# VectorE's per-batch steps split over four slots, and the output projection's bias added by TensorE

**Profiler page.** The page is one execution under the profiler, slowest core; times in us unless marked ns, Lnnn a source line. Parts: engine busy times, 40 slices in busy tenths (PEclk is TensorE's granted clock), DMA queues, the critical chain, the costliest instruction groups (busy, mean ns, idle before and its releaser), DMA issues.

```text
span 1030.0 us, 20586 instructions
## 1 busy us (share of the span) xinstructions
PE 873.4 (85%) x6004; PEld 355.4 (35%) x6004; DVE 790.8 (77%) x2361; ACT 685.2 (67%) x1012; POOL 782.6 (76%) x1243
## 2 busy tenths in 40 slices
PE   4479988898998979897989798989989897987875
PEld 2222223233433333242324232324333333354543
DVE  6676677888888877887888778888888882758855
ACT  0258867768586767675777667676868795833563
POOL 3998888888888878887888788888888852435444
PEclk9679999999899989898999899998999998998988
DMA  4354444365665655553546564646555656486992
GB/s 111 74 103 83 96 94 96 73 127 118 127 121 107 135 98 133 108 123 80 119 112 127 113 131 101 129 104 128 119 109 128 124 133 134 96 234 190 290 348 103
DMA packets 328027, 130.82 MB, mean 127 GB/s; under 512 B 280033, under 2 KB 323841, under 8 KB 327937
## 3 DMA queue, kind: packets, MB, share of 16 engines
q1 hardware_dynamic: 317152, 120.23, 52.6%
q10 hardware_dynamic: 10784, 9.58, 3.0%
HBM read 37.49 MB, written 25.17 MB: 61 GB/s over the span
## 4 chain that ended last, share of the span: by engine, by line
POOL 42%; issue 26%; DVE 13%; PE 10%; ACT 4%; SPq 2%; DMA 2%; POOLq 1%; DVEq 0%; ACTq 0%
POOL rn L513 16%; POOL xr L598 4%; POOL rstd L513 3%; POOL yrstd L513 3%; ACT res L683 2%; POOL value_acc L571 2%; POOL xrn L513 2%; PE f L1016 2%; PE coll_ps L882 1%; PE score L1117 1%; DMA xnT<-xn_parts 1%; POOL r L513 1%; PE f L908 1%; POOL yvar L519 1%; POOL v L527 1%
## 5 line engine op out<-in xcount | busy, mean ns | idle before, releaser
L683 ACT ACTIVATE res<-score 128x1024 f32<-128x1024 f32 x512 | 489.3, 1027 | 133.0 <-PE score L865 131.9
L513 POOL TENSOR_TENSOR rn<-sums,minus_half 128x32 f32<-128x32 f32 x64 | 362.1, 5658 | 6.3 <-DVE sums L1284 6.2
L882 PE MATMUL coll_ps<-res,vpad 128*32 128x512 f32 x2048 | 274.6, 609 | 0.0
L865 PE MATMUL score<-stack 64*128 64x512 f16 x1024 | 174.6, 393 | 37.6 <-ACT res L683 35.2
L865 PEld LDWEIGHTS score<-stack 64*128 64x128 f16 x1024 | 40.0, 94 | 218.4 <-ACT res L683 158.9
L908 PE MATMUL f<-wqk_hi,zT 128*128 128x512 f16 x256 | 91.9, 401 | 1.2 <-ACT gate_q L754 0.5
L908 PE MATMUL f<-wv_hi,zT 128*128 128x272 f16 x256 | 65.1, 316 | 20.7 <-DVE v_raw L1264 14.6
L519 POOL TENSOR_TENSOR yvar<-ymv,ln_eps 128x1 f32<-128x1 f32 x64 | 14.7, 230 | 85.3 <-DVE ymv L1354 85.3
L513 POOL TENSOR_TENSOR xrn<-xss,minus_half 128x1 f32<-128x1 f32 x64 | 42.1, 657 | 45.6 <-DVE xss L1383 45.6
L882 PEld LDWEIGHTS coll_ps<-res,vpad 128*32 128x32 f32 x2048 | 43.8, 109 | 78.9 <-issue 63.0
L971 PE MATMUL b<-wo,coll 128*128 128x256 f32 x248 | 69.9, 404 | 0.0
(11 more groups left out here) (188 smaller groups left out, 1793.9 us busy)
## 6 DMA issues: line engine op xcount, KB each, us to landing
xs<-in_L_attn_x_dram SPq DMA_DIRECT2D x64, 128.0 KB, 3.0
xr<-in_L_attn_x_dram SPq DMA_DIRECT2D x64, 128.0 KB, 2.3
x_scratch<-x SPq DMA_DIRECT2D x64, 128.0 KB, 2.1
combine_scratch<-combT SPq DMA_DIRECT2D x16, 512.0 KB, 3.5
out_dram<-res ACTq DMA_DIRECT2D x16, 512.0 KB, 5.4
stack<-x_scratch SPq DMA_DIRECT2D x8, 512.0 KB, 6.2
stack<-combine_scratch SPq DMA_DIRECT2D x8, 512.0 KB, 6.9
res<-x_scratch SPq DMA_DIRECT2D x8, 512.0 KB, 5.8
```

Source lines behind the costliest of these rows:

```text
L513: return nc.gpsimd.tensor_tensor(dst, src, minus_half[:, 0:n], ALU.pow)
L683: nc.scalar.activation(res[:, u, 2 * t:2 * t + 2, :], score_ps[t][:, :, :], ACT.Tanh, bias=-THRESH * SHARP / 2, scale=SHARP / 2).then_inc( ...
L865: last = nc.tensor.matmul(score_ps[t][:, odd, :], stack[rows, b % 2, 1, pair, k * P:(k + 1) * P], stack[rows, b % 2, 0, pair, :], start=Tr ...
L882: last = nc.tensor.matmul(coll_ps[32 * q:32 * q + 32, :], vpad[:, b % 2, k, pair, HD * odd:HD * odd + 2 * HD], res[:, 2 * (w // 2) + q // ...
```

**Starting point.**

- profiled execution, its span: 1031.85 us, 1030.0 us
- busy, share of the span: PE 85%, DVE 77%, POOL 76%, ACT 67%
- granted TensorE clock: 0.935 of full on average, 0.94 from 400 to 600 us
- TensorE's slots, between starts of the same weighted sum (503.98, 515.49, 526.91, 542.54, 557.13 us): 11.51 and 11.42 us, then 15.63 us (this one holds the end of VectorE's slot j == 3), then 14.59 us (this one holds `slot_inputs`, 2.78 us)
- `disp_es` on DVE, once a batch (526.51 to 528.71 us): 0.88 us for the two first parts, 1.41 us for the two rests
- `comb_parts` on DVE, once a batch (542.81 us): 0.68 and 1.22 us
- `xr<-xr,bo_all` on POOL, 64 times: 55.6 us, mean 868 ns
- chain that ended last: POOL 42%, issue 26%, DVE 13%, PE 10%

**Task.**

```python
# attention part, 16 heads of 16
x_norm = layernorm(x) * ln_w + ln_b
q, k = l2norm(heads(x_norm @ Wq)), l2norm(heads(x_norm @ Wk))
v = heads(x @ Wv)
res = sigmoid((q @ k.T - THRESH) * SHARP)
mod = res * (q @ gq)[..., :, None] * (k @ gk)[..., None, :]
attn = merge_heads(mod @ v) @ Wo + bo
x1 = layernorm(x + attn)
# soft mixture of experts, 16 experts of 16 slots
xn = layernorm(x1) * gamma + beta
logits = (l2norm(xn) * scale) @ l2norm(mu)          # 512 tokens x 256 slots in each batch
dispatch = softmax(logits, over the experts' axis as written)
combine = softmax(logits, over all 256 slots)
slot_in = dispatch.T @ xn
out = combine @ (gelu(slot_in @ w1 + b1) @ w2 + b2)
x = layernorm(x1 + out)
```

**Modification.**

- On VectorE, `normalise_dispatch` is cut in three. The reciprocals (`invert_sums`) and half `k = 0` stand at `j == 3` ahead of `normalise`, which waits for GpSimd's `rstd`; half `k = 1` stands at `j == 0` ahead of `first_norm`, which waits for GpSimd's `yrstd`. Before, all of it stood at the end of the slot `j == 3`.
- `split_combine` moves from the end of the slot `j == 0` to `j == 1`: part 0 ahead of `first_norm`, part 1 ahead of `normalise`.
- `clamp_squares`, which GpSimd's `rn` waits for, stands ahead of `column_max`.
- The bias `bo` is no longer added on GpSimd. VectorE makes a two-row float16 form of it once, and one more TensorE product (32 rows, 256 columns, float16) opens each chunk's projection. `y` waits for the load of `xr` and no longer for GpSimd. `bo` as loaded lies in `logitT`.

```diff
@@ gpsimd, slot
-                    c = s - 4
-                    if chunk_ok(c):
-                        if c == 0:
-                            pool.wait_ge(weight_loaded, 16 * WEIGHTS)
-                        pool.wait_ge(xr_loaded[c % 2], times(i, 16 * (c // 2 + 1), 16 * LOOP_SLOTS // 2))
-                        nc.gpsimd.tensor_tensor(xr[:, c % 2, :], xr[:, c % 2, :], bo_all[:], ALU.add)\
-                            .then_inc(xb_ready, 1)
@@ tensor, output_projection
+                    if c == 0:
+                        pe.wait_ge(bo_step, 5)
+                    nc.tensor.matmul(wo_bank(c), first_two[:], bo_parts[:], start=True, stop=False)
                     for k in range(KC):
                         last = nc.tensor.matmul(wo_bank(c), coll[:, b % 2, k, j * P:(j + 1) * P], wo[:, k, :],
-                                                start=(k == 0), stop=(k == KC - 1))
+                                                start=False, stop=(k == KC - 1))
@@ vector
+                def split_bo():
+                    nc.vector.tensor_scalar(bo_hi, bo_all[0:32, :], W_SCALE, None, ALU.mult).then_inc(bo_step, 1)
+                    nc.vector.tensor_scalar(first_two[:], over(ident[0:32, 0], P), ident[0:32, 1:2], 1.0 / W_SCALE, ALU.add, ALU.mult)\
+                        .then_inc(bo_step, 1)
...
                     if step == 0:
                         dve.wait_ge(wo_ready, per_slot(i, c + 1))
-                        dve.wait_ge(xb_ready, per_slot(i, c + 1))
+                        dve.wait_ge(xr_loaded[c % 2], times(i, 16 * (c // 2 + 1), 16 * LOOP_SLOTS // 2))
                         nc.vector.tensor_tensor(y[:, c % 2, :], wo_bank(c), xr[:, c % 2, :], ALU.add).then_inc(y_step, 1)
...
+                def normalise_dispatch(i, b, k):
+                    if k == 0:
+                        dve.wait_ge(esum_ready, per_batch(i, 2 * b + 2, 2))
+                        if b >= 1:
+                            dve.wait_ge(disp_turned, per_batch(i, 16 * b, 16))
+                    nc.vector.tensor_scalar(disp_es[:, 0, k, :], logitT[:, b % 2, k, :], esum[:, b % 2, k:k + 1], None, ALU.mult)\
+                        .then_inc(disp_split, 1)
+                    dve.wait_ge(disp_split, per_batch(i, 4 * b + 2 * k + 1, 4))
+                    nc.vector.scalar_tensor_tensor(out=disp_es[:, 1, k, :], in0=logitT[:, b % 2, k, :], scalar=esum[:, b % 2, k:k + 1],
+                                                   in1=disp_es[:, 0, k, :], op0=ALU.mult, op1=ALU.subtract).then_inc(disp_split, 1)
@@ vector, slot
+                    if j == 0 and batch_ok(b - 3):
+                        normalise_dispatch(i, b - 3, 1)
+                    if j == 1 and batch_ok(b - 3):
+                        split_combine(i, b - 3, 0)
                     if chunk_ok(s - 5):
                         first_norm(i, s - 5)
                     if chunk_ok(s + 6):
                         sum_squares(i, s + 6)
+                        clamp_squares(i, s + 6)
+                    if j == 1 and batch_ok(b - 3):
+                        split_combine(i, b - 3, 1)
+                    if j == 3 and batch_ok(b - 2):
+                        invert_sums(i, b - 2)
+                        normalise_dispatch(i, b - 2, 0)
                     if j == 2 and batch_ok(b - 2):
                         column_max(i, b - 2)
-                    if chunk_ok(s + 6):
-                        clamp_squares(i, s + 6)
                     if chunk_ok(s + 8) and s > -8:
                         normalise(i, s + 8)
...
-                    if j == 3 and batch_ok(b - 2):
-                        normalise_dispatch(i, b - 2)
                     if chunk_ok(s + 5):
                         normalise_qk(i, s + 5)
                         split_qk(i, s + 5)
-                    if j == 0 and batch_ok(b - 3):
-                        split_combine(i, b - 3)
...
+                    if s == 1:
+                        split_bo()
```

More of the change, by code:

```diff
@@ L95, in seq_block_kernel @@
         kg_bias = sb("kg_bias", [P, H])
-        bo_all = sb("bo_all", [P, D])
+        bo_parts = sb("bo_parts", [32, D], F16)
+        first_two = sb("first_two", [32, P], F16)
         gamma_all = sb("gamma_all", [P, D])
@@ L160, in seq_block_kernel @@
         logitT = sb("logitT", [P, 2, KC, T])
+        bo_all, bo_low = logitT[:, 1, 0, 0:D], logitT[0:32, 0, 0, 0:D]
+        bo_hi = logitT[0:32, 0, 1, 0:D // 2].bitcast(F16)
         cmin = sb("cmin", [P, KC])
@@ L215, in seq_block_kernel @@
         gate_ready, gate_copied, coll_done = sem("gate_ready"), sem("gate_copied"), sem("coll_done")
-        wo_ready, xb_ready = sem("wo_ready"), sem("xb_ready")
+        wo_ready = sem("wo_ready")
         y_step, yrstd_ready, y_scale, v1_step = sem("y_step"), sem("yrstd_ready"), sem("y_scale"), sem("v1_step")
         x1_ready, r1_ready = sem("x1_ready"), sem("r1_ready")
+        bo_step = sem("bo_step")
         xn_step, xrn_ready, xss_clamped = sem("xn_step"), sem("xrn_ready"), sem("xss_clamped")
@@ L671, in _ @@
                 weight(wo[:], Wo.rearrange("(k p) n -> p k n", p=P))
-                weight(bo_all[:], bo.unsqueeze(0).broadcast_to([P, D]))
+                weight(bo_all, bo.unsqueeze(0).broadcast_to([P, D]))
                 weight(gamma_all[:], gamma.unsqueeze(0).broadcast_to([P, D]))
@@ L1184, in fold_gate_bias @@
                     nc.vector.tensor_reduce(kg_bias[:], heads(qn[:, 0:D]), AX_X, ALU.add).then_inc(kg_folded, 2)
+                def split_bo():
+                    nc.vector.tensor_scalar(bo_hi, bo_all[0:32, :], W_SCALE, None, ALU.mult).then_inc(bo_step, 1)
+                    nc.vector.tensor_scalar(first_two[:], over(ident[0:32, 0], P), ident[0:32, 1:2], 1.0 / W_SCALE, ALU.add, ALU.mult)\
+                        .then_inc(bo_step, 1)
+                    dve.wait_ge(bo_step, 1)
+                    nc.vector.scalar_tensor_tensor(out=bo_low, in0=bo_all[0:32, :], scalar=W_SCALE, in1=bo_hi,
+                                                   op0=ALU.mult, op1=ALU.subtract).then_inc(bo_step, 1)
+                    dve.wait_ge(bo_step, 3)
+                    nc.vector.tensor_scalar(bo_low, bo_low, ident[0:32, 1:2], None, ALU.mult).then_inc(bo_step, 1)
+                    dve.wait_ge(bo_step, 4)
+                    nc.vector.scalar_tensor_tensor(out=bo_parts[:], in0=bo_hi, scalar=ident[0:32, 0:1], in1=bo_low,
+                                                   op0=ALU.mult, op1=ALU.add).then_inc(bo_step, 1)
                 def square_mu():
@@ L1405, in scale_logits, with split_combine @@
                                             accum_out=rmin[:, b % 2, t:t + 1]).then_inc(log_step, 1)
-                def split_combine(i, b):
+                def split_combine(i, b, part):
+                    if part == 1:
+                        dve.wait_ge(comb_split, per_batch(i, 2 * b + 1, 2))
+                        nc.vector.scalar_tensor_tensor(out=comb_parts[:, :, 1, :], in0=logit[:, b % 2, :, :], scalar=W_SCALE,
+                                                       in1=comb_parts[:, :, 0, :], op0=ALU.mult, op1=ALU.subtract).then_inc(comb_split, 1)
+                        return
                     dve.wait_ge(row_exp, per_batch(i, TC * (b + 1), TC))
@@ L1412, in split_combine @@
                     nc.vector.tensor_scalar(comb_parts[:, :, 0, :], logit[:, b % 2, :, :], W_SCALE, None, ALU.mult).then_inc(comb_split, 1)
-                    dve.wait_ge(comb_split, per_batch(i, 2 * b + 1, 2))
-                    nc.vector.scalar_tensor_tensor(out=comb_parts[:, :, 1, :], in0=logit[:, b % 2, :, :], scalar=W_SCALE,
-                                                   in1=comb_parts[:, :, 0, :], op0=ALU.mult, op1=ALU.subtract).then_inc(comb_split, 1)
                 def column_max(i, b):
@@ L1422, in column_max, with invert_sums @@
                     nc.vector.tensor_reduce(cmin[:], logitT[:, b % 2, :, :], AX_X, ALU.min).then_inc(soft_max, 1)
-                def normalise_dispatch(i, b):
+                def invert_sums(i, b):
                     dve.wait_ge(col_exp, per_batch(i, KC * (b + 1), KC))
@@ L1469, in drain_slot @@
                     if j == 3 and batch_ok(b - 2):
-                        normalise_dispatch(None, b - 2)
+                        invert_sums(None, b - 2)
+                        for k in range(KC):
+                            normalise_dispatch(None, b - 2, k)
                     if batch_ok(n - 1):
@@ L1473, in drain_slot @@
                     if j == 0 and batch_ok(b - 3):
-                        split_combine(None, b - 3)
+                        for part in range(2):
+                            split_combine(None, b - 3, part)
                         if b - 3 == B - 1:
@@ L1541, in slot @@
                         split_qk(i, s + 5)
-                    if j == 0 and batch_ok(b - 3):
-                        split_combine(i, b - 3)
+                    if s == NCH:
+                        for part in range(2):
```

(1 more changed line is left out.)

**Predicted.** The prediction took TensorE's exchange with VectorE to bound a batch. Recovering 39 us of waits and slow clock, less 7 to 13 us for the bias product, gave about 28 us net: 1003 us, range 982 to 1028 us.

**Outcome.** New time over old: 0.9642, so faster.

The kernel after takes 994.11 us (median of 4 runs, 993.95 to 995.31) beside 1031.09 us for the kernel before on the same chip: ratio 0.9642, 95% interval 0.9625 to 0.9659, so 3.6% or 37 us less.

A forecast was written before the change was run, and what follows sets the result against it.

The forecast's parts named there:

- 39 us recovered: TensorE's waits for y in full slots and the slowed clock behind them: 60% of 65 us taken as recovered.
- The fourth slot is the one that loses, through VectorE's block at j == 3.: TensorE stands 2.33 us before y's transposes, then runs at a lower clock; the slot loses about 4 us against 11.5.
- A batch is 53.15 us and could be 49.: A batch of four TensorE slots takes 53.15 us, its fourth 15.63 us; without that slot's loss, 49 us.
- Y no longer waits for GpSimd: On VectorE, y is freed of its wait for GpSimd; claimed beside the spread steps, with no size of its own.
- GpSimd's 55.6 us leave an engine that is seldom last.: Taking 55.6 us off GpSimd leaves it seldom last once y is free of it; no separate gain given.
- The bias product at 7 to 13 us.: One more TensorE product in 64 slots, at 0.11 to 0.2 us each, costs 7 to 13 us.
- The clock.: TensorE's slowed clock behind its waits for y costs about half as much again as the waits' 45 us.
- The combine steps.: On VectorE, split_combine lands in two waits at j == 1, where TensorE has its longest slot; no size given.

**Why the prediction was right, and which of its steps were not.**

The main cause is this. The slots had two limits at once that were almost equally tight, and the change removes both. One is VectorE's blocks of per-batch work ahead of `y`, for which TensorE stood before its transposes. The other is a loop in which `y` waited for GpSimd's addition to `xr`, and GpSimd's next slot for VectorE's `ymv` behind that `y`. With the steps spread but the addition left on GpSimd the kernel took 1.0018 of the time before; with the bias moved but the blocks left, 0.9967; with both, 0.9642. The sum of the parts is 0.15%, the whole is 3.6%. That it is the wait, and not only GpSimd's load, one more kernel shows: after the change, with an addition of the same shape on GpSimd for which nobody waits, 0.9778.

- **Direction and size.** 1003 us was forecast with a range of 982 to 1028 us, and 994.11 us were measured. Of 37 us, 28 were foreseen, as 39 us recovered less about 11 us for the bias product. Without the product the kernel is 42 us quicker than before, with it 37 us, so both terms come out near. The 39 us were 60% of 65 us of waits and slow clock, and nothing in the profile gave the 60%: that this term fits is in part luck.
- **"The fourth slot is the one that loses, through VectorE's block at j == 3."** Right for the kernel before. From 400 to 800 us TensorE waited 2.33 us there in three batches; where the turn of VectorE's loop fell on it, 5.51 and 5.91 us. After the change the batch shown has no wait for `y`, and the total from 400 to 800 us fell from 24.7 to 4.7 us; the two waits left, 2.33 and 2.40 us, stand at the turn of the loop. With the dispatch block alone put back the kernel took 1034.77 us, all of the gain lost. But to take the block away was not enough: with the steps spread and the addition left on GpSimd, TensorE waited for `y` 18 times where it had waited 10 times, and no time was gained.
- **"A batch is 53.15 us and could be 49."** Right in substance: a batch without the turn of the loop took 49.99 us, the bias product in it.
- **"Y no longer waits for GpSimd" as a side gain.** This step failed. It got no term of its own; the profile before showed 8.3 us of such waits in 400, and the forecast put the gain down to the spread steps. The waits were small while VectorE's blocks made `y` late anyway. With the blocks spread and the addition left, they grew to 27.4 us in the same stretch, from one `xr` to the next took 13.45 us, and the gain was nil. About 1 us of the 13.45 us came from the moved steps, which lengthen GpSimd's small ones; that was not foreseen either. The sum came out near the truth because both halves were in the change: by its reasoning spreading alone was forecast at 997 to 1005 us, and it took 1032.58 us.
- **"GpSimd's 55.6 us leave an engine that is seldom last."** Wrong. With an addition of the same shape put back that nobody waits for, the ratio rose from 0.9642 to 0.9778, 14 us. In the kernel after GpSimd's first step of a slot, `yvar`, no longer waits for VectorE in 14 of 32 slots from 400 to 800 us, where it always had before; VectorE in turn waits there for `rstd` (9.2 us) and `yrstd` (10.1 us), and with the addition put back TensorE's wait for the logits, which need `xrn`, grew from 2.2 to 4.6 us.
- **The bias product at 7 to 13 us.** Rather too dear. From its start to the next one's are 0.21 us, at the upper end of the 0.11 to 0.2 us foreseen, but without the product the ratio was 0.9593 against 0.9642: about 5 us, with intervals that overlap, so that 7 us is not excluded.
- **The clock.** Right in kind: the mean granted clock from 400 to 600 us rose from 0.94 to 0.99. Behind a wait of 2.33 us before the change the granted clock was 0.50 from 534.2 to 537.5 us, which is the lower level of 1.2 GHz, and 1.00 from 520 to 530 us, ahead of the wait; the weighted sum took 1.58 us instead of 1.07 us. The page "TensorE: Matmul & The Clock Gate" of the Trainium skill, section "What's actually happening", gives a warm and a cold state of 2.4 and 1.2 GHz that follow how busy the engine was; the trace agrees, with float16 products of 256 columns starting 0.21 to 0.22 us apart behind the wait (534.68, 534.89 and 535.11 us) and 0.11 us apart a slot later (548.24 and 548.35 us). How much of the 37 us is clock and how much is wait no run here separates.
- **The combine steps.** The forecast gave them no term: they were to fall into two waits. With them alone back in one block at the end of j == 0, the kernel took 1026.31 us (1015.93 to 1034.1), 0.9937: about 30 us of 37 lost by the ratios, 24 us in the quickest four of ten runs, the profiled run with waits of 1.49 us in the slot j == 1. So each of the two blocks, 1.9 us of combine steps and 3.0 us of dispatch steps with their reciprocals, costs most of the gain by itself. Why the kernel with only the dispatch block back (1.0034) is slower than the one with both blocks back (0.9967) is open.

**What to carry to other kernels.**

When three engines hand work round a loop, a wait of small total in the profile may be small only because another wait covers it; price each dependency by the loop that it closes (here 53.46 us for four slots with `y` waiting for GpSimd, against 49.99 us without), not by its idle time. Where two limits are nearly equal, each remedy alone can measure as next to nothing, so try them together before either is thrown away. And an engine at 76% busy can help to set the pace if all its steps stand in one chain: an addition of 0.77 us a slot on GpSimd cost 14 us even with nobody waiting for its result.

**What the runs showed of the hardware that was not expected.**

**VectorE's moved steps lengthen GpSimd's small ones.** GpSimd and VectorE in the kernel after:

```profile
509.57 0.71 POOL L529 TENSOR_TENSOR v<-v,yrstd 128x1 f32<-128x1 f32 x1
...
522.92 1.05 POOL L539 TENSOR_TENSOR var_eps<-mv,ln_eps 128x1 f32<-128x1 f32 x1
```
```profile
509.49 0.75 DVE L1457 SCALAR_TENSOR_TENSOR disp_es<-logitT,esum,disp_es 128x512 f16<-128x512 f32 x1
...
522.70 1.22 DVE L1424 SCALAR_TENSOR_TENSOR comb_parts<-logit,comb_parts 128x1024 f16<-128x1024 f32 x1
```

Steps of one column that take 0.19 us in most slots take 0.71 and 1.05 us, and end within 0.05 us of VectorE's operation. From 400 to 800 us the mean of `var_eps` rose from 197 to 385 ns, and that of `v<-v,yrstd` from 213 to 307 ns. The page "SBUF — State Buffer" of the Trainium skill, section "Summary: rules for kernel authors", says that a VectorE operation with two SBUF inputs and a GpSimd operation that reads SBUF exclude each other, so that the second one stands until the first is done. The trace agrees. VectorE's gap was free for VectorE, but not for the engine that it waited for there: GpSimd's small steps from `yvar` to `gate_k` take 4.5 us a slot on average before, 5.0 us after, and 5.1 us in the kernel with the steps spread and the bias left on GpSimd.

**The turn of a loop costs VectorE 2.5 us.** The loop of eight slots runs four times. At each of the three places where it starts again, ahead of the first `qk`, all kernels have 2.2 to 2.8 us of "issue" idle time on VectorE, 103 to 112 us apart. The kernel after still pays it, and behind it stand TensorE's only two waits for `y` from 400 to 800 us, of which this is one:

```profile
455.57 0.69 DVE L1285 SCALAR_TENSOR_TENSOR qk<-f,qk_bias 128x512 f32<-128x512 f32 x1 [2.53 <-issue]
```
```profile
456.72 0.43 PE L992 MATMUL b<-ident,logit 128*128 128x128 f32 x2 [2.33 <-DVE y L1360]
```

The page "Runtime: NRT & Kernel Launch" of the Trainium skill, section "Instruction fetch mechanics", says that a taken branch to a page that is not held makes the engine fetch it before it goes on. The gap stands where the loop turns; that it is the fetch was not tried.
